# Attention and FFN on one core: queries split over partitions, scores on two halves of the rows

**Trace summary.** The page is one execution under the profiler, slowest core; times in us unless marked ns, Lnnn a source line. Parts: engine busy times, 40 slices in busy tenths (PEclk is TensorE's granted clock), DMA queues, the critical chain, the costliest instruction groups (busy, mean ns, idle before and its releaser), DMA issues.

```text
span 401.2 us, 7036 instructions
## 1 busy us (share of the span) xinstructions
PE 390.0 (97%) x2510; PEld 317.0 (79%) x2510; DVE 290.1 (72%) x567; ACT 233.8 (58%) x400; POOL 160.4 (40%) x170
## 2 busy tenths in 40 slices
PE   7789989999999999999999999999999999999997
PEld 7774868679984998769985898849986799849887
DVE  5677998498965897488965898578974988636541
ACT  4467565783469446793368544693367743692460
POOL 3590246620385026730385124840286213830210
PEclk9889999999999999999999999999999999999999
DMA  4900010000200011000200002000200000000101
GB/s 123 302 5 2 2 52 2 1 2 26 81 0 2 28 37 42 0 0 26 78 0 0 15 11 78 0 0 26 78 0 0 0 26 26 2 1 2 52 2 52
DMA packets 13303, 11.85 MB, mean 30 GB/s; under 512 B 2739, under 2 KB 13031, under 8 KB 13287
## 3 DMA queue, kind: packets, MB, share of 16 engines
q1 hardware_dynamic: 12743, 11.60, 9.0%
q10 hardware_dynamic: 544, 0.03, 0.1%
HBM read 7.44 MB, written 4.19 MB: 29 GB/s over the span
## 4 chain that ended last, share of the span: by engine, by line
PE 85%; DVE 7%; ACT 4%; SPq 2%; DMA 1%; issue 1%; DVEq 0%
PE g_ps L331 21%; PE g_ps L283 18%; PE s_ps L380 11%; PE t_ps L370 8%; PE s_ps L314 8%; PE t_ps L283 5%; PE s_ps L305 4%; PE t_ps L291 3%; PE s_ps L283 3%; DVE att L741 2%; ACT rden L571 1%; DMA wo_raw<-in_L_xattn_Wo_dram 1%; DVE s_sub L733 1%; DVE smax L729 1%; DVE qT L706 1%
## 5 line engine op out<-in xcount | busy, mean ns | idle before, releaser
L331 PE MATMUL g_ps<-x2nT,w 128*128 128x512 f32 x384 | 98.9, 395 | 0.7 <-ACT x2nT L543 0.7
L906 POOL TENSOR_TENSOR hT<-h_f,hT 128x512 fp32r<-128x512 f32 x56 | 72.0, 1286 | 53.9 <-ACT h_f L558 52.8
L564 ACT ACTIVATE pT<-t_ps 128x640 f32<-128x640 f32 x62 | 43.8, 706 | 70.4 <-PE t_ps L370 69.9
L283 PEld LDWEIGHTS g_ps<-w,hT 128*128 128x128 f32 x648 | 75.9, 188 | 6.2 <-issue 5.7
L331 PEld LDWEIGHTS g_ps<-x2nT,w 128*128 128x128 f32 x384 | 68.6, 188 | 13.6 <-ACT h_f L558 1.4
L283 PE MATMUL g_ps<-w,hT 128*128 128x256 f32 x648 | 78.0, 278 | 0.0
L729 DVE TENSOR_REDUCE smax<-s_ps 128x8 f32<-128x616 f32 x64 | 50.9, 796 | 25.2 <-PE s_ps L314 24.6
L878 POOL TENSOR_TENSOR xb<-x_sb,bo_bc 128x1024 f32<-128x1024 f32 x8 | 19.0, 2380 | 93.9 <-DVE xn L693 93.9
L733 DVE TENSOR_TENSOR s_sub<-s_ps,smax 128x616 f32<-128x616 f32 x64 | 51.2, 800 | 5.6
L380 PE MATMUL s_ps<-pT,v_cur 128*64 128x512 f32 x240 | 54.5, 598 | 0.0
L314 PE MATMUL s_ps<-k_cur,qT 128*128 128x308 f32 x256 | 52.1, 326 | 2.2 <-DVE qT L706 2.2
(11 more groups left out here) (96 smaller groups left out, 436.9 us busy)
## 6 DMA issues: line engine op xcount, KB each, us to landing
x_sb<-in_x_dram SPq DMA_DIRECT2D x7, 512.0 KB, 3.6
out_dram<-x2b SPq DMA_DIRECT2D x14, 256.0 KB, 2.1
w_raw<-in_L_ffn_W_dram SPq DMA_DIRECT2D x2, 1024.0 KB, 8.3
x_sb<-in_x_dram SPq DMA_DIRECT2D x2, 256.0 KB, 3.1
out_dram<-x2b SPq DMA_DIRECT2D x4, 128.0 KB, 1.7
ctx_sb<-in_ctx_dram SPq DMA_DIRECT2D x1, 308.0 KB
wq_raw<-in_L_xattn_Wq_dram SPq DMA_DIRECT2D x1, 256.0 KB, 4.6
wo_raw<-in_L_xattn_Wo_dram SPq DMA_DIRECT2D x1, 256.0 KB, 4.9
```

What stands on the lines that cost most here:

```text
L283: last = nc.tensor.matmul(o, lhs(a, s), rhs(b, s), start=(j == 0), stop=(j == n - 1))
L331: last = nc.tensor.matmul(g_ps[:, k % 2, :], w1[:, a, c, k * P:(k + 1) * P], x2nT[:, b, c, :], start=(a == b == c == 0), stop=(b == LO and ...
L564: nc.scalar.activation(pT[:, hf, :, t * P:(t + 1) * P], subT(first, k).rearrange("p (c t) -> p c t", t=P), ACT.Exp, scale=SCALE).then_inc( ...
L906: nc.gpsimd.tensor_tensor(hT[:, LO, k, :], h_f[:, k % 2, :], f(hT[:, HI, k, :]), ALU.subtract).then_inc(h_lo, 1)
```

**Timings so far.**

- median of three runs: 402.9 us (402.26 to 402.99)
- profiled execution: 402.94 us, span 401.2 us, mean granted TensorE clock 0.991
- busy in the span: PE 390.0 us (97%), PE weight loads 317.0 (79%), VectorE 290.1 (72%), ScalarE 233.8 (58%), GpSimd 160.4 (40%)
- chain that ended last: PE 85%, VectorE 7%, ScalarE 4%
- scores (L314): 256 matmuls, 52.1 us busy, 326 ns each
- transposes of the units (L370): 310 matmuls, 44.8 us busy, 276 ns each
- first FFN layer (L331): 384 matmuls, 98.9 us busy, 395 ns each
- queries, high and low part: ScalarE 32 x 684 ns (64 x 512), VectorE 32 x 748 ns (64 x 512)

**Reference program.**

```python
def reference(x, ctx, Wq, bq, Wk, bk, Wv, bv, Wo, bo, W1, b1, W2, b2):
    # x: (4, 1024, 256), ctx: (4, 77, 256); 16 heads of 16, one key and value head for all
    xn = layernorm(x)
    qh = (xn @ Wq + bq).reshape(4, 1024, 16, 16).transpose(0, 2, 1, 3)
    kh, vh = ctx @ Wk + bk, ctx @ Wv + bv
    p = softmax(einsum('bhqd,bkd->bhqk', qh, kh) / sqrt(16))
    a = einsum('bhqk,bkd->bhqd', p, vh).transpose(0, 2, 1, 3).reshape(4, 1024, 256)
    x = x + a @ Wo + bo
    h = relu(layernorm(x) @ W1 + b1)        # W1: (256, 1024)
    return x + h @ W2 + b2
```

**Patch.** A query tile now holds the high parts of 128 components, and a second one their low parts (`qT` [128, 2, 2, 512]). So the split takes one instruction of 128 partitions on each of ScalarE and VectorE where it took two of 64. The scores of a unit are six matmuls with 64 rows each: in each of the three passes one for the group in partitions 0 to 63 and one for that in 64 to 127, into different PSUM banks; `score_ps` counts two for a unit. In the first step the second scores go ahead of the matmuls on `sel`, the four warming matmuls behind them are gone, the query split on ScalarE no longer stands behind the load of Wo, the weights are split between the units, and the next block's normalization comes behind the attention. In the second step the FFN begins three units ahead. Cut diff:

```diff
-WARM_CTX, WARM_SCORES, WARM_ATT, WARM_ROWS = 11, 4, 16, 5
+WARM_CTX, WARM_ATT, WARM_ROWS = 11, 16, 8
+
+UNIT_PIECES = 5
...
-        qT = sb("qT", [P, GROUPS, BLK], F32R)
+        qT = sb("qT", [P, 2, KC, BLK], F32R)
...
             def scores(u):
                 hf, t = divmod(u, NT)
-                for j in range(2):
-                    for a in (HI, LO):
+                for a, b in PASSES:
+                    for j in range(2):
+                        rows = slice(j * GD, (j + 1) * GD)
                         last = nc.tensor.matmul(s_ps[:, 2 * (u % 2) + j, 0:GROW],
-                                                qT[:, 2 * hf + j, t * P:(t + 1) * P],
-                                                k_cur[:, a, :, :].rearrange("p h k -> p (h k)"),
-                                                start=(a == HI), stop=(a == LO))
-                last.then_inc(score_ps, 1)
+                                                qT[rows, a, hf, t * P:(t + 1) * P],
+                                                k_cur[rows, b, :, :].rearrange("p h k -> p (h k)"),
+                                                start=(a == b), stop=(b == LO))
+                        if b == LO:
+                            last.then_inc(score_ps, 1)
...
-                transpose_rows(xn, xn_done, xnT_ps, 1)
-                keep_warm(WARM_ATT, s_ps[:, 2, :])
+                keep_warm(WARM_ATT, t_ps[:, 1, :])
                 eng.wait_ge(w_lo_pool, 1)
                 output_half(0, 0, True)
                 output_half(0, 1, True)
+                transpose_rows(xn, xn_done, xnT_ps, 1)
+                keep_warm(WARM_ROWS, s_ps[:, 3, :])
                 eng.wait_ge(xnT_lo, 4)
-                queries()
-                keep_warm(WARM_ROWS, t_ps[:, 1, :])
+                queries(parts=(0,))
                 transpose_rows(xn2, xn2_done, x2nT_ps, 0)
+                queries(parts=(1,))
+
+            def unit(i, k):
+
+                eng.wait_ge(sub_done, 8 * i + k + 1)
+                if k >= 1:
+                    eng.wait_ge(e_done, 8 * i + k)
+                transpose_unit(k)
+
+            def second_units():
+
+                eng.wait_ge(w_lo_pool, 1 + len(w1_pieces))
+                ffn_in(0, 0, False)
+                ffn_in(0, 1, False)
+                scores_0(1)
+                ffn_in(0, 2)
+                scores_1(1)
+                for k in range(UNITS):
+                    unit(1, k)
+                    if k + 3 < FC:
+                        ffn_in(0, k + 3)
+                    elif k == UNITS - 3:
+                        eng.wait_ge(w_lo_pool, 1 + len(pieces))
+                        eng.wait_ge(hf_done, FC - 1)
+                        eng.wait_ge(h_lo, 3)
+                        ffn_out_part(0, 0, 3)
+                    elif k == UNITS - 2:
+                        eng.wait_ge(h_lo, 6)
+                        ffn_out_part(0, 3, 6)
 
             def step(i, more, second=False):
 
                 if second:
-                    eng.wait_ge(w_lo_pool, 1 + len(pieces))
-                if second:
-                    ffn_in(i - 1, 0, False)
-                    scores_0(i)
-                    ffn_in(i - 1, 1, False)
-                    scores_1(i)
-                for k in range(UNITS):
-                    if not second or k >= 2:
+                    second_units()
+                else:
+                    for k in range(UNITS):
                         ffn_in(i - 1, k)
-                    eng.wait_ge(sub_done, 8 * i + k + 1)
-                    if k >= 1:
-                        eng.wait_ge(e_done, 8 * i + k)
-                    transpose_unit(k)
+                        unit(i, k)
...
-                ffn_out(0)
+                if second:
+                    ffn_out_part(0, 6, FC).then_inc(y_ps, 1)
+                else:
+                    ffn_out(0)
...
             scores_0(0)
+            scores_1(0)
             eng.wait_ge(setup_pool, SEL_MADE)
             eng.wait_ge(v_made, 1)
             for c in range(PC):
                 last = nc.tensor.matmul(g_ps[:, 0, c * NB * DH:(c + 1) * NB * DH], sel[:, c * P:(c + 1) * P],
                                         v_f[:, :, :].rearrange("k b d -> k (b d)"), start=True, stop=True)
             last.then_inc(setup_pe, 1)
-            scores_1(0)
-            keep_warm(WARM_SCORES, t_ps[:, 0, :])
 
             first_step()
             step(1, True, True)
...
             def query_high(i, m):
                 eng.wait_ge(q_ps, 2 * i + m + 1)
-                for j in range(2):
-                    nc.scalar.activation(qT[0:GD, 2 * m + j, :], s_ps[j * GD:(j + 1) * GD, query_bank(m), :], ACT.Identity,
-                                         bias=bq_sb[:, 2 * m + j:2 * m + j + 1]).then_inc(q_hi, 1)
+                nc.scalar.activation(qT[:, HI, m, :], s_ps[:, query_bank(m), :], ACT.Identity,
+                                     bias=bq_sb[:, m:m + 1]).then_inc(q_hi, 1)
...
+            def both_inverses(hf):
+
+                eng.wait_ge(log_done, 4 * (hf + 1))
+                nc.scalar.activation(rden[:, hf, :], rden[:, hf, :], ACT.Exp, scale=-1.0).then_inc(inv_done, 2)
+
             def first_step():
 
                 for k in range(UNITS):
                     exponential(0, k, True)
-                    if k < len(pieces) - EARLY_PIECES:
-                        weight_high(EARLY_PIECES + k)
+                    if k == 0:
+                        eng.wait_ge(wo_loaded, 16)
+                        nc.scalar.activation(wo[:, HI, :, :], wo_raw[:, :, :], ACT.Copy).then_inc(w_hi, 1)
+                    elif k <= UNIT_PIECES:
+                        weight_high(k - 1)
                     if k == FIRST_VALUES[-1]:
                         denominators_log(0, 0, True)
-                denominators_inverse(0, 0)
+                denominators_log(0, 1, True)
+                both_inverses(0)
                 inv_std(0, 1)
-                for g in range(1, VB):
+                for g in range(2, VB):
                     denominators_log(0, g, True)
                     denominators_inverse(0, g)
                 att_high(0, 0)
                 att_high(0, 1)
+                for k in range(UNIT_PIECES, len(pieces)):
+                    weight_high(k)
                 rows_high(xnT, xnT_ps, xnT_hi, 1)
+                inv_std(1, 0)
+                rows_high(x2nT, x2nT_ps, x2nT_hi, 0)
                 query_high(1, 0)
-                inv_std(1, 0)
                 query_high(1, 1)
-                rows_high(x2nT, x2nT_ps, x2nT_hi, 0)
 
             def step(i, more, second=False):
 
+                if second:
+                    for k in range(3):
+                        hidden(0, k)
                 for k in range(UNITS):
-                    if second and k == 0:
-                        hidden(0, 0)
-                        hidden(0, 1)
                     exponential(i, k)
-                    if not second or k >= 2:
+                    if not second:
                         hidden(i - 1, k)
+                    elif k + 3 < FC:
+                        hidden(0, k + 3)
...
-            eng.wait_ge(wo_loaded, 16)
-            nc.scalar.activation(wo[:, HI, :, :], wo_raw[:, :, :], ACT.Copy).then_inc(w_hi, 1)
             eng.wait_ge(bias_loaded, 32)
             query_high(0, 0)
             query_high(0, 1)
             eng.wait_ge(setup_pe, 4)
             nc.scalar.activation(v_rows[:, :, :, :].rearrange("p c b d -> p (c b d)"),
                                  g_ps[:, 0, 0:PC * NB * DH], ACT.Copy).then_inc(v_made, 1)
-            for k in range(EARLY_PIECES):
-                weight_high(k)
...
-            def query_low(i, groups):
-                for g in groups:
-                    m, j = divmod(g, 2)
-                    eng.wait_ge(q_hi, GROUPS * i + g + 1)
-                    nc.vector.scalar_tensor_tensor(qT[GD:P, g, :], s_ps[j * GD:(j + 1) * GD, query_bank(m), :],
-                                                   bq_sb[:, g:g + 1], f(qT[0:GD, g, :]),
-                                                   ALU.add, ALU.subtract).then_inc(q_lo, 1)
+            def query_low(i, m):
+                eng.wait_ge(q_hi, KC * i + m + 1)
+                nc.vector.scalar_tensor_tensor(qT[:, LO, m, :], s_ps[:, query_bank(m), :], bq_sb[:, m:m + 1],
+                                               f(qT[:, HI, m, :]), ALU.add, ALU.subtract).then_inc(q_lo, 1)
...
-                attention(0, 0, True)
-                normed(0, xn, x_sb, xn_done, 1)
-                for g in range(1, VB):
+                for g in range(VB):
                     attention(0, g, True)
                 att_low(0, 0)
                 att_low(0, 1)
-                rows_low(xnT, xnT_hi, xnT_lo, 1)
+                normed(0, xn, x_sb, xn_done, 1)
                 for tp in range(2):
                     residual(0, tp, block_out(tp, True))
                 residual_moments(0)
-                query_low(1, (0,))
```

(34 more changed lines are left out.)

**Predicted.** TensorE, busy 97% of the span, was taken to bound all steps but the first. Scores' 4.8 us saving cancelled 4.8 charged for shape changes; 4.1 from the first step and 0.3 from the FFN gave 402.9 - 4.4 = 398.5 us, range 390 to 407.

**Effect.** New time over old: 1.0393, so slower.

The changed kernel takes 418.14 us (417.3 to 419.56, four runs) against 402.58 us: a ratio of 1.0393, 95% interval 1.0355 to 1.0431. It is 15.6 us slower.

The account below looks back on a forecast made before the run.

Parts of the forecast that it names:

- the price of the change of shape: Later steps, every score group: 0.17 us would be 9.5 us in full; half charged, 4.8, so scores come out even.
- the sign of it: Before the products with the values, which use half of the columns, the same five transposes take 0.17 us longer.
- The case named as the strongest for the other side: Score groups: 0.17 us in and out, 0.25 more a unit, 14 us in all, 412.5 us; slower by over 0.2%: 0.28.
- The six matmuls: Scores of a later unit: six weight loads take 0.56 us against 0.65, saving 0.09; over 56 units 4.8 us.
- the pace of loading: Scores: each of six matmuls loads its own weights at the transposes' spacing, 0.094 us apart.
- The 4.4 us of gain in the first two steps: 4.1 us off the first step's chain and some 0.3 for the FFN's earlier start.
- about 1 was forecast: First step: the query split no longer waits for the load ending at 13.17, worth about 1 us by estimate.
- the warming matmuls, 1.7: First step: the warming matmuls go off its chain, 1.71 us.
- The normalization's 1.38 us: First step: the next block's normalization goes off its chain, 1.38 us.
- the FFN's earlier start in the second step: Counted as some 0.3 us of gain beside the first step's 4.1.

**Why the prediction was wrong.**

The forecast was 398.5 us, 4.4 less than before; measured were 418.14, 15.6 more than before (402.58 in the same comparison).

**The main cause is the change between 64-row and 128-row work on TensorE.** The old order of the first two steps with the new scores alone takes 415.4 us, 11.9 more than before (403.5 in that comparison); the new order with the old scores takes 405.6, 2.1 more. And the price is the change of shape by itself, not the scores: one matmul of 16 columns per unit, added to the kernel before, costs 19.7 us more with 64 rows (429.26 us) than with all 128 (409.56). In the later steps that is 2.35 us a step, 0.29 us at each unit; 3.15 of the 19.7 us lie in the first step, where the granted clock differed too. In the changed kernel it is to be seen around each score group: the transposes ahead hold TensorE 0.63 us instead of 0.47, the FFN behind 1.50 instead of 1.37, with the weight-load queue idle for 0.17 and 0.18 us at the two borders. The Trainium skill, TensorEngine Tiling (Array Packing), section Key Properties, states that changing the tiling mode drains TensorE; the trace agrees, with these two holes in place of loads that before ran on without one.

**The step that failed: the price of the change of shape was charged too low, and on one side only.** The prediction had seen the sign of it, transposes 0.17 us longer ahead of matmuls that use half of the columns. It charged half of that at every score group (0.085 us) without a reason for the half, charged nothing for going back to 128 rows, and took the scores to come out even. Entering alone cost the full 0.16, and leaving again cost 0.13 in the group behind: 0.29 us a unit where 0.085 was charged. The case named as the strongest for the other side, 0.17 us in and out and 0.25 us more per unit, is what happened: a unit takes 2.75 us instead of 2.48 to 2.50. There the whole kernel was put at 412.5 us because the first step's gain was still counted.

**The six matmuls were sized about right, and the saving was small.** The prediction gave 0.56 us for six loads at the transposes' pace, against 0.65 for the four matmuls of before. The group measured 0.62. So the third pass does cost little time, but what it saves is 0.03 us a unit, and a later step still takes 48.26 us against 46.04. The reason given, the pace of loading, was not tested by itself. The exchanged loops (three passes in one half, then three in the other) took 420.0 us and left the group at 0.63 us, so the alternation of the two halves, which was the point of the layout, did not set that pace.

**The 4.4 us of gain in the first two steps did not arrive at the end.** Early on there was more than that: in the changed kernel the output projection starts at 39.96 us instead of 45.60. But only part of it is what was forecast. The first scores start 1.9 us earlier (14.23 instead of 16.09; about 1 was forecast), and the warming matmuls, 1.7, are gone. Another 1.5 us lie in the matmuls on `sel` and the second scores, 2.45 us instead of 3.96: from 17 to 21 us the granted clock of TensorE was 0.50 before and 1.00 after, and the forecast had no term for that. The normalization's 1.38 us brought nothing here: from the last group of products with the values to the projection it is 8.7 us in both, as VectorE now waits 3.78 us for the reciprocals of the denominators (`rden`), where it waited 1.68. Then the gain is given back in three places.

First, the next block's normalization was counted as leaving the chain; it only moved behind the attention, where GpSimd is subtracting weight pieces. This is the timeline of VectorE and GpSimd in the changed kernel:

```profile
40.36 3.79 POOL L943 TENSOR_TENSOR w<-w_raw,w 128x512 fp32r<-128x512 f32 x3 [12.25 <-ACT w L668]
40.40 1.28 DVE L716 SCALAR_TENSOR_TENSOR y<-rstd 128x4 f32<-128x4 f32 x1
...
41.72 1.23 DVE L719 SCALAR_TENSOR_TENSOR vy<-mv,y 128x4 f32<-128x4 f32 x1
...
42.98 1.19 DVE L722 SCALAR_TENSOR_TENSOR istd<-vy,rstd 128x4 f32<-128x4 f32 x1
```

Three steps that take 0.16 us each elsewhere take as long as one GpSimd subtraction each, 3.2 us more in all. When two of the three subtractions were moved away (in the new order with the old scores), two of the steps fell to 0.16 us, so it is the subtraction that holds them. The Trainium skill, SBUF — State Buffer, section SBUF: two separate sides, states that a VectorE instruction with two SBUF inputs and a GpSimd instruction that reads SBUF exclude each other at a shared port pair, which one of them holds for its whole length; the trace agrees, 1.28, 1.23 and 1.19 us beside subtractions of 1.28.

Second, TensorE waits in order. The queries' first half waits for that normalization, and the transposes for the FFN stand behind it. Waits of TensorE, first lines, in the changed kernel:

```profile
PE s_ps L306 <- DVE xnT L732: 2.2, 1, 2.2
...
PE t_ps L284 <- DVE attT L742: 1.6, 1, 1.6
PE t_ps L292 <- DVE xn L726: 1.6, 1, 1.6
PE g_ps L364 <- DVE attT L742: 1.4, 1, 1.4
```

Behind the longest of them the granted clock of TensorE was down. Windows of the changed kernel (us, TensorE busy, granted clock, DMA share, GB/s):

```profile
46.00:50.00 4.00, 1.87 (x17) 1.00 0.00 0
50.00:53.00 3.00, 2.88 (x8) 0.54 0.00 0
```

The clock was near its lower level, 1.2 of 2.4 GHz, after a stretch in which TensorE was busy 1.87 of 4.00 us; six query matmuls took 2.62 us (50.12 to 52.74), where the other six took 1.48. So the FFN began at 55.47 us, 0.2 later than before (55.25). The lower clock cost 1.1 us here. It need not come every time: one of the changed kernel's four runs had a mean clock of 1.000 over its span and took 417.30 us, still 14.7 more than before.

Third, the FFN's earlier start in the second step, counted as 0.3 us of gain, takes work from behind the values: 18 matmuls of the second layer run before them, and the output projection then waits 1.62 us for the attention's low part, a wait that was not there before. With the new order and the old scores that projection begins at 92.51 us instead of 90.39, and those 2.1 us, of which 1.2 are there when the FFN begins (56.48 instead of 55.25), are the whole loss of 405.6 against 403.5.

**What to carry to other kernels.**

Count how often neighbouring matmuls differ in the rows or columns of the array that they use, and charge each border on both sides, by adding one small matmul of that shape to the kernel if no row shows it: here a border pair cost 0.29 us, and the scores saved 0.03. A shape that is used in short groups between full ones pays at each group, so it has to be put into few long groups. Work taken off a chain has to be followed to where it is put: a small VectorE step beside a long GpSimd instruction, or a TensorE queue that waits in order, can put it back on.

**What was not expected of the hardware.**

- Six 64-row matmuls of 308 columns hold TensorE 0.62 us with the halves in turn and 0.63 us one half after the other. I had expected 0.42 us more for the latter.
- VectorE steps of 4 elements per partition took 1.19 to 1.28 us beside GpSimd's subtractions and 0.16 us without.
- With the new order of the first two steps and the old scores TensorE waited 2.25 us for the queries' rows and the mean granted clock from 51 to 54 us, behind that wait, was 0.66; with seven of the eight weight pieces split between the units instead of five, the same wait of 2.25 us, later by 0.5 us, left the clock at 1.00 from 50 to 56 us. In the 5.00 us ahead of the queries TensorE was busy 2.75 us in both, so what it had done there does not tell the two apart.
- In the same two kernels the clock from 17 to 21 us was 1.00 with five pieces and 0.50 with seven, behind waits of TensorE of 0.27 and 0.73 us in the first and of 0.44 and 0.73 us in the second.
